# Set-up reordered around the folded keys, and layer-norm statistics for two tiles at once, in a fused cross-attention and feed-forward kernel

**Profiler page.** The page is one execution under the profiler, slowest core; times in us unless marked ns, Lnnn a source line. Parts: engine busy times, 40 slices in busy tenths (PEclk is TensorE's granted clock), DMA queues, the critical chain, the costliest instruction groups (busy, mean ns, idle before and its releaser), DMA issues.

```text
span 155.7 us, 3233 instructions
## 1 busy us (share of the span) xinstructions
PE 134.4 (86%) x940; PEld 105.8 (68%) x940; DVE 134.3 (86%) x374; ACT 117.7 (76%) x390; POOL 109.9 (71%) x156
## 2 busy tenths in 40 slices
PE   5994996997999989999995999678499998999772
PEld 5883965876999989999995878224246443544561
DVE  0169999998799989998999978999998999999982
ACT  3039497768999979999997797777629878887740
POOL 7046378665977699999988773479957778886420
PEclk9999999999999999999999999999959999999999
DMA  4999999300000000000000000033374546664422
GB/s 120 279 383 365 397 354 377 123 0 4 2 0 0 0 4 0 0 2 4 0 0 2 4 0 0 0 67 67 67 117 104 122 103 136 134 139 102 101 69 99
DMA packets 22065, 14.98 MB, mean 96 GB/s; under 512 B 14305, under 2 KB 20642, under 8 KB 22050
## 3 DMA queue, kind: packets, MB, share of 16 engines
q1 hardware_dynamic: 21842, 14.68, 33.8%
q10 hardware_dynamic: 208, 0.12, 0.3%
HBM read 9.29 MB, written 2.10 MB: 73 GB/s over the span
## 4 chain that ended last, share of the span: by engine, by line
DVE 37%; PE 31%; issue 13%; ACT 9%; DMA 4%; POOL 2%; POOLq 1%; SPq 1%; ACTq 0%; DVEq 0%
PE bank L981 11%; PE bank L953 10%; DVE h_sb L809 7%; DVE h_amax L814 4%; DMA wv_sb<-wv 4%; ACT expd L471 4%; PE bank L966 4%; DVE x_sb L840 3%; DVE neg_max L614 2%; DVE a_lo L768 2%; DVE h_step L820 2%; DVE bw_hi L641 2%; DVE bw_lo L643 2%; PE bank L1092 2%; DVE pt_lo L634 2%
## 5 line engine op out<-in xcount | busy, mean ns | idle before, releaser
L471 ACT ACTIVATE expd<-bank,exp_bias,rstd 128x77 f32<-128x77 f32 x128 | 51.2, 433 | 3.0 <-DVE exp_bias L624 3.0
L1058 PE MATMUL bank<-w_q,xq_t 128*128 128x512 bf16 x128 | 33.3, 389 | 2.3 <-DVE h_sb L809 2.0
L471 ACT ACTIVATION_READ_ACCUMULATOR expd<-bank,exp_bias,rstd 128x1 f32 x128 | 28.5, 223 | 0.0
L379 POOL TENSOR_SCALAR h_rounded<-h_sb,h_mul 128x1024 f32<-128x1024 f32 (+1 forms) x16 | 17.6, 1102 | 13.6 <-DVE h_mul L827 13.5
L523 ACT ACTIVATE g_relu<-bank 128x512 f32<-128x512 f32 x32 | 19.0, 595 | 10.2 <-PE bank L1058 10.0
L981 PE MATMUL bank<-bw_hi,pt_hi 128*128 128x256 f32 x80 | 20.4, 290 | 2.8 <-DVE x_sb L649 1.6
L809 DVE TENSOR_TENSOR h_sb<-bank,g_sq 128x512 f32<-128x512 f32 x32 | 21.8, 680 | 0.6 <-ACT g_sq L529 0.6
L529 ACT ACTIVATE g_sq<-g_relu 128x512 f32<-128x512 f32 x32 | 20.2, 630 | 1.2
L326 POOL TENSOR_TENSOR probs<-expd,inv_sum 128x512 f32<-128x512 f32 x16 | 16.9, 1056 | 5.7 <-DVE inv_sum L629 5.7
L1058 PEld LDWEIGHTS bank<-w_q,xq_t 128*128 128x128 bf16 x128 | 11.9, 100 | 12.6 <-issue 2.7
L981 PE MATMUL bank<-bw_lo,pt_hi 128*128 128x256 f32 x80 | 19.8, 283 | 0.0
(11 more groups left out here) (105 smaller groups left out, 301.3 us busy)
## 6 DMA issues: line engine op xcount, KB each, us to landing
xt_sb<-x_t SPq DMA_DIRECT2D x4, 512.0 KB, 10.0
x_sb<-x SPq DMA_DIRECT2D x8, 256.0 KB, 9.8
out<-x_sb SPq DMA_DIRECT2D x16, 128.0 KB, 1.9
w_sb<-wg_t SPq DMA_DIRECT2D x1, 1024.0 KB, 9.6
w_sb<-wu_t SPq DMA_DIRECT2D x1, 1024.0 KB, 12.5
w_sb<-wd_t SPq DMA_DIRECT2D x1, 1024.0 KB, 14.3
wq_sb<-wq_t SPq DMA_DIRECT2D x1, 512.0 KB, 5.9
wo_sb<-wo SPq DMA_DIRECT2D x1, 512.0 KB
```

The source lines that it names most:

```text
L379: pool.tensor_scalar(h_rounded[:, u, 0:n], h_sb[:, u, 0:n], h_mul[:, u:u + 1], MAGIC, ALU.mult, ALU.add).then_inc(hr_done, 1)
L471: last = act.activation(expd[:, u, h * CTX:(h + 1) * CTX], ps[:, col:col + CTX], ACT.Exp, bias=exp_bias[:, u, h:h + 1], scale=rstd[:, bass ...
L1058: last = pe.matmul(ff_place(t, f)[m], xq_t[:, u, k, :], w_q[:, 2 * m + k, f * HF:(f + 1) * HF], start=(k == 0), stop=(k == KD - 1))
```

**Old kernel.**

| | us |
|---|---|
| time, median of 3 runs (lowest to highest) | 156.47 (155.92 to 157.43) |
| the profiled execution's own time | 157.56 |
| its span | 155.7 |
| PE busy (TensorE) | 134.4 (86%) |
| DVE busy (VectorE) | 134.3 (86%) |
| ACT busy (ScalarE) | 117.7 (76%) |
| POOL busy (GpSimd) | 109.9 (71%) |

**Computes.**

```python
# x (2, 1024, 256), ctx (2, 77, 192), FF width 1024, all float32
q = (layernorm(x) @ Wq).reshape(B, N, 8, 64)
k = (ctx @ Wk).reshape(B, 77, 8, 64);  v = (ctx @ Wv).reshape(B, 77, 8, 64)
attn = softmax(einsum('bihd,bjhd->bhij', q, k) * 64 ** -0.5)
x = x + einsum('bhij,bjhd->bihd', attn, v).reshape(B, N, 512) @ Wo + bo

# act_quant: round(x * 127 / max|x|) back to x's scale, per row
# weight_quant: clip(round(w / mean|w|), -1, 1) * mean|w|
n = layernorm(x)
g, u = act_quant(n) @ weight_quant(w_gate).T, act_quant(n) @ weight_quant(w_up).T
h = square(relu(g)) * u
x = x + act_quant(h) @ weight_quant(w_down).T
```

**Change tried.**

- Loads: Wo, its bias and the first tiles of x are loaded ahead of w_gate rather than w_gate ahead of them.
- TensorE: V is projected in two halves, one before and one after the products that give A.
- Evicting V: all eight copies are ScalarE's and stand after the copies of A's high part. Before, ScalarE did four ahead of A and VectorE four.
- Weight sums: the mean of w_up is summed by ScalarE between its steps 0 and 1, and no longer by VectorE between the maxima of tiles 0 and 1.
- Statistics: one `bn_stats` runs over two tiles whose elements alternate. Its statistics of the even and of the odd elements are those of the two tiles, so `bn_aggr` is gone. Centring and the row maxima of the second layer norm are done for two tiles at once, at every second step.
- The negated maxima of the scores are written to unused columns of a PSUM bank and read from there.

```diff
         probs = sb("probs", [P, 2, PAD])
         pt_hi = sb("pt_hi", [P, PT, P], F32R)
         pt_lo = sb("pt_lo", [P, PT, P], F32R)
-        neg_max = sb("neg_max", [P, 2, H])
         exp_sum = sb("exp_sum", [P, 2, H])
         inv_sum = sb("inv_sum", [P, 2, H])
         exp_bias = sb("exp_bias", [P, 2, H])
 
-        stats = sb("stats", [P, TILES, 6])
-        mv = sb("mv", [P, TILES, 2])
+        stats = sb("stats", [P, TILES, 3])
         var_eps = sb("var_eps", [P, TILES])
         rstd = sb("rstd", [P, TILES])
-        stats2 = sb("stats2", [P, 2, 6])
-        mv2 = sb("mv2", [P, TILES, 2])
+        stats2 = sb("stats2", [P, TILES, 3])
         var_eps2 = sb("var_eps2", [P, TILES])
         rstd2 = sb("rstd2", [P, TILES])
 
...
         bank = [stack.enter_context(nc.psum_tensor(f"bank{n}", [P, 512], F32)) for n in range(8)]
 
 
+        neg_max = [bank[2 * u][:, HALF:HALF + H] for u in range(2)]
         pt_ps = (bank[4][:, 0:3 * P], bank[5][:, 0:2 * P])
         PT_CUT = (slice(0, 3), slice(3, PT))
         ht_ps = {LAST - 2: bank[0][:, :].bitcast(F16), LAST - 1: bank[1][:, :].bitcast(F16)}
...
             sp.dma_start(wq_sb[:, :, :], wq_t.rearrange("(c p) n -> p c n", p=P)).then_inc(q_in, 16)
             sp.dma_start(wv_sb[:, :, :], wv.rearrange("(c p) n -> p c n", p=PC)).then_inc(v_in, 16)
             load_xt(0)
-            load_w(0, wg_t)
             load_x(0)
             sp.dma_start(wo_sb[:, :, :], wo.rearrange("(c p) n -> p c n", p=P)).then_inc(o_in, 16)
             sp.dma_start(bo_sb[:, :], bo.rearrange("(a n) -> a n", a=1)).then_inc(o_in, 16)
+            load_w(0, wg_t)
             load_w(1, wu_t)
             load_xt(1)
             load_x(1)
...
                 pool.tensor_tensor(xt_lo[:, t % RING, :, :], xt_sb[:, t, :, :], xt_hi[:, t % RING, :, :].bitcast(F32),
                                    ALU.subtract).then_inc(xt_lo_done, 1)
 
-            def centre(t):
-
-                one = bass.ds(t, 1)
-                pool.wait_ge(agg2_done, t + 1)
-                pool.tensor_tensor(xc_sb[:, one, :], x_sb[:, one, :],
-                                   mv2[:, one, 0:1].to_broadcast([P, 1, D]),
+            def centre(pair):
+
+                both = slice(2 * pair, 2 * pair + 2)
+                pool.wait_ge(stats2_done, pair + 1)
+                pool.tensor_tensor(xc_sb[:, both, :], x_sb[:, both, :],
+                                   stats2[:, both, 1:2].to_broadcast([P, 2, D]),
                                    ALU.subtract).then_inc(xc_done, 1)
 
             def invert_std2(half):
...
                 normalise(t, u)
                 for ahead in SPLIT_IN[t]:
                     split_x(ahead)
-                if after(t, 2):
-                    centre(t - 2)
+                if t % 2 and after(t, 3):
+                    centre((t - 3) // 2)
 
             SPLIT_IN = ((7, 8), (), (9, 10), (11, 12), (13,), (), (14,), (), (), (), (), (15,), (), (), (), ())
             for t in range(4):
...
 
                 act.wait_ge(w_in[n], 16)
                 if n:
-                    act.wait_ge(w_abs_done, 1)
+                    act.wait_ge(w_abs_done, n)
                 act.activation(h_rounded[:, :, :].rearrange("p u f -> p (u f)"), w_sb[:, 2 * n:2 * n + 2, :].rearrange("p c n -> p (c n)"),
                                ACT.Abs, accum_out=w_sum[:, n:n + 1]).then_inc(w_abs_done, 1)
 
...
                            ACT.Copy).then_inc(k_copied, 1)
             act.activation(kv_t[:, 3, :], bank[7][:, 0:B * CTX], ACT.Copy).then_inc(k_copied, 1)
 
-            act.wait_ge(v_done, 1)
-            act.wait_ge(v_zeroed, 1)
-            for e in range(2):
-                for place, ps in v_blocks(0, e):
-                    act.activation(place, ps, ACT.Copy).then_inc(v_copied, 1)
             for g in range(AG):
                 c, ps, heads = a_place(g)
                 act.wait_ge(a_done, g + 1)
...
                                ps[:, 0:2 * B * CTX].rearrange("p (h b j) -> p h b j", h=2, b=B),
                                ACT.Copy).then_inc(a_hi_done, 1)
 
+            act.wait_ge(v_zeroed, 1)
+            for n in range(2):
+                act.wait_ge(v_done, n + 1)
+                for e in range(2):
+                    for place, ps in v_blocks(n, e):
+                        act.activation(place, ps, ACT.Copy).then_inc(v_copied, 1)
             sum_w(0)
             exps(0, 0)
             exps(1, 1)
             step(0, 0)
+            sum_w(1)
             step(1, 1)
             sum_w(2)
             step(2, 0)
...
         def _(dve):
             def ln_stats(g):
 
-                for t in range(g * XG, (g + 1) * XG):
-                    tile_stats(t)
+                for pair in range(g * XG // 2, (g + 1) * XG // 2):
+                    pair_stats(pair)
                 gather_stats(g)
 
-            def tile_stats(t):
-
-                if t % XG == 0:
-                    dve.wait_ge(x_in[t // XG], 16 * B)
-                dve.bn_stats(stats[:, t, :], x_sb[:, t, :]).then_inc(stats_done, 1)
+            def pair_stats(pair):
+
+                both = slice(2 * pair, 2 * pair + 2)
+                if pair % (XG // 2) == 0:
+                    dve.wait_ge(x_in[2 * pair // XG], 16 * B)
+                dve.bn_stats(stats[:, both, :].rearrange("p t s -> p (t s)"),
+                             x_sb[:, both, :].rearrange("p t d -> p d t")).then_inc(stats_done, 1)
 
             def gather_stats(g):
-                for t in range(g * XG, (g + 1) * XG):
-                    dve.wait_ge(stats_done, t + 1)
-                    dve.bn_aggr(mv[:, t, :], stats[:, t, :]).then_inc(mv_done, 1)
-                dve.wait_ge(mv_done, (g + 1) * XG)
-                dve.tensor_scalar(var_eps[:, g * XG:(g + 1) * XG], mv[:, g * XG:(g + 1) * XG, 1], LN_EPS, None,
-                                  ALU.add).then_inc(ve_done, 1)
+                dve.wait_ge(stats_done, (g + 1) * XG // 2)
+                dve.tensor_scalar(var_eps[:, g * XG:(g + 1) * XG], stats[:, g * XG:(g + 1) * XG, 2], 1.0 / D, LN_EPS,
+                                  ALU.mult, ALU.add).then_inc(ve_done, 1)
 
             def centre_q():
 
...
                 if after(t, 2):
                     dve.wait_ge(exp_done, t - 1)
                 for n in range(2):
-                    last = dve.tensor_reduce(neg_max[:, u, n * H // 2:(n + 1) * H // 2],
+                    last = dve.tensor_reduce(neg_max[u][:, n * H // 2:(n + 1) * H // 2],
                                              bank[2 * u + n][:, 0:HALF].rearrange("p (h j) -> p h j", j=CTX),
                                              AX_X, ALU.max, negate=True)
                 last.then_inc(max_done, 1)
...
                 dve.wait_ge(max_done, t + 1)
                 if isinstance(t, int) and t % XG == 0:
                     dve.wait_ge(rstd_done, t // XG + 1)
-                dve.tensor_scalar(exp_bias[:, u, :], neg_max[:, u, :], rstd[:, bass.ds(t, 1)], None,
+                dve.tensor_scalar(exp_bias[:, u, :], neg_max[u], rstd[:, bass.ds(t, 1)], None,
                                   ALU.mult).then_inc(bias_done, 1)
 
             def invert(t, u):
...
                 dve.tensor_tensor(x_sb[:, one, :], x_sb[:, one, :], bank[7][:, 0:D].unsqueeze(1),
                                   ALU.add).then_inc(x1_done, 1)
 
-            def residual_stats(t, u):
-                dve.wait_ge(x1_done, t + 1)
-                dve.bn_stats(stats2[:, u, :].unsqueeze(1), x_sb[:, bass.ds(t, 1), :]).then_inc(stats2_done, 1)
-
-            def aggregate(t, u):
-                dve.wait_ge(stats2_done, t + 1)
-                dve.bn_aggr(mv2[:, bass.ds(t, 1), :].rearrange("p a b -> p (a b)"), stats2[:, u, :]
-                            ).then_inc(agg2_done, 1)
+            def residual_stats(pair):
+                both = slice(2 * pair, 2 * pair + 2)
+                dve.wait_ge(x1_done, 2 * pair + 2)
+                dve.bn_stats(stats2[:, both, :].rearrange("p t s -> p (t s)"),
+                             x_sb[:, both, :].rearrange("p t d -> p d t")).then_inc(stats2_done, 1)
 
             def add_eps(half):
                 tiles = slice(half * PER_BATCH, (half + 1) * PER_BATCH)
-                dve.wait_ge(agg2_done, (half + 1) * PER_BATCH)
-                dve.tensor_scalar(var_eps2[:, tiles], mv2[:, tiles, 1], LN_EPS, None, ALU.add).then_inc(ve2_done, 1)
-
-            def magnitude(t):
-
-                one = bass.ds(t, 1)
-                dve.wait_ge(xc_done, t + 1)
-                dve.tensor_reduce(x_amax[:, one], xc_sb[:, one, :], AX_X, ALU.max,
+                dve.wait_ge(stats2_done, (half + 1) * PER_BATCH // 2)
+                dve.tensor_scalar(var_eps2[:, tiles], stats2[:, tiles, 2], 1.0 / D, LN_EPS, ALU.mult,
+                                  ALU.add).then_inc(ve2_done, 1)
+
+            def magnitude(pair):
+
+                both = slice(2 * pair, 2 * pair + 2)
+                dve.wait_ge(xc_done, pair + 1)
```

(59 more changed lines are left out.)

**Effect.** The kernel now needs 2.7% less time.

Both kernels were measured in four runs each. The changed kernel took 152.86 us (median; 151.99 to 155.22), the kernel before 156.83 us (155.92 to 157.43). The ratio is 0.9725, with a 95% interval from 0.9665 to 0.9786: 2.1 to 3.4% faster. Measured again beside the experiments, it was 152.26 us against 157.22, ratio 0.969 (0.9626 to 0.9753). Medians are of all runs, while ratios and their intervals leave out the disturbed ones, so that a ratio is not always the quotient of the medians beside it.

What follows compares the result with a forecast made beforehand. The set-up's chain, mostly VectorE's, bounds until about 32 us, then TensorE to about 75 us, then VectorE's stream. Gains of 2.3 us by step 2 and 0.9 us in the loop sum to 3.2 us: 153.4 us, range 151.9 to 155.8.

Steps and rivals of the forecast that it cites:

- The set-up term: Set-up, up to the start of step 2: of 3.8 us removed from the chain, about 2.3 us gained.
- The step that failed in it: Set-up: the exponentials of tile 0 bind before VectorE does, so about 2.3 of 3.8 us is gained.
- ScalarE's added work: Set-up: four more evictions, about 1 us, and a sum like one of 1.91 us, mostly fitting into ScalarE's idle time.
- The loop term: Attention loop, about 76 to 100 us, where VectorE leads: shared statistics save some 0.25 us a tile, about 0.9 us.
- the maxima in PSUM: Attention loop: negated maxima kept in PSUM, counted as zero gain.
- as estimated (0.7): Attention loop: one statistics instruction over two tiles takes 0.7 us in place of 1.17 us.
- The strongest way to the other side: Set-up: w_gate lands later, ScalarE's first sum begins near 17.6 us, exponentials start 0.9 us late: 158.0 us.

**Why the prediction was right in its time, and where it went wrong.**

The forecast was 153.4 us, faster by about 2%; 152.86 us was measured against 156.83, and 152.26 us against 157.22 when measured again. The direction was right and the time close. Its sum had two terms, 2.3 us in the set-up and 0.9 us in the attention loop, and the way to each was partly wrong. (The two make 3.2 us, which off the 156.47 us known then is 153.3 and not 153.4.) In the profiles the terms measured 2.33 and 1.95 us. That the median of four runs fell within 0.6 us of the forecast is partly luck: one of the four was disturbed (155.22 us), and the others took 151.99 to 153.37 us.

**The main cause.** Two things of like size made the kernel faster. The reordered set-up starts step 2 of the attention loop at 36.0 us instead of 38.3; the kernel with the set-up's part alone took 155.04 us against 157.22 (ratio 0.9877). And VectorE's stream in the loop was freed of waits for GpSimd and of work: the time from step 2 to step 13 fell from 48.00 to 46.05 us, and the kernel with that part alone took 155.4 us (ratio 0.9824). Of these 1.95 us, 1.68 stand between steps 12 and 13, where TensorE had waited 1.61 us for VectorE and no longer does.

**The set-up term, 2.3 us, was right in size, in profiles where a load came early.** Step 2 began 2.33 us sooner. V's second half did move behind A, the first scores began near 14 us instead of 15.7, the weight sum of 2.19 us left VectorE's chain, and TensorE's steps kept their length behind it (41.69 us from step 2 to step 12, 41.96 before). But in two other profiles with the new set-up and the full clock there, a load of x transposed landed near 20.0 and 20.3 us instead of 18.7, and step 2 began at 37.3 and 37.6 us: 0.8 to 1.0 us sooner than before, not 2.3.

**The step that failed in it: which wait ends last then.** The prediction said that ScalarE's exponentials of tile 0 would set the start of step 0 once VectorE did not. They ended in time for VectorE to take the reciprocals of their sums at 20.47 us, but the probabilities, which are made with these, began only at 22.22 us. What bound was GpSimd, busy with splits of x that had waited for a load of x transposed; the load landed at 18.7 us (19.2 us in the profile of the kernel before, and 18.8 us in another profile with the old load order); the same bytes stand ahead of it in either order. The kernel before had slack there: these reciprocals came at 23.35 us, and GpSimd stood idle for 0.90 us until then. With the probabilities of tile 0 put ahead of the splits that wait for the load, step 0 began at 22.8 us instead of 23.7, but the splits then held up step 1, step 2 gained only 0.2 us, and the kernel was no faster (152.77 us). The new order also makes the kernel feel when the load lands: it did so between 18.5 and 20.3 us in profiles of kernels with this load order, and the start of step 0 followed, 23.5 to 25.3 us. Why it landed early or late is open: the order was the same.

**ScalarE's added work fitted, as predicted.** The added weight sum, 1.96 us, went into the stretch where ScalarE had idled 2.19 us, and at step 2 ScalarE still waited 0.67 us for TensorE.

**The loop term, 0.9 us, was half of what came, because the maxima in PSUM were counted as zero.** That is the mis-sized step: the term measured 1.95 us. Its place was right, in the stretch from about 76 us on where VectorE leads. With the maxima put back into SBUF and nothing else changed, the time from step 2 to step 13 was 48.20 us instead of 46.05. (The whole kernel took 155.62 us, 3.4 us more; in its profile another 1.57 us had arisen before step 2, where the load of x transposed had landed 1.57 us later.) The scaling of a tile's maxima works on only eight values in each partition. Reading SBUF, it took 0.23 us when GpSimd was idle and up to 1.14 us when it met a GpSimd instruction on SBUF, and it ended within 0.05 us of that instruction in the longest cases. Reading PSUM, it took 0.23 us each time, beside a GpSimd instruction or not. That contention is the cause, and not a dearer SBUF, is shown by the run that kept the maxima in SBUF and used the form of the same multiplication that also writes a sum: 0.22 us each time, 46.08 us from step 2 to step 13, and 152.35 us in all.

The Trainium skill, "SBUF — State Buffer", section "Who interferes with whom", has the rule behind this: VectorE in a mode that uses two ports and GpSimd take one shared pair of ports in turn, each for a whole instruction, and `tensor_scalar` can enter such a mode, but not the form that also writes its accumulator. The traces agree in both halves, with 1.14 us for the plain form and 0.22 us for the other beside the same 1.13 us rounding of a weight. By the Trainium skill, "VectorE: DVE Perf Modes", section "Why PSUM operands drop a tier", an operand in PSUM rules that mode out; the 0.23 us beside a 1.12 us rounding agrees.

**What pairing was worth depended on the maxima.** One statistics instruction over two tiles took 0.704 us, as estimated (0.7), in place of 1.17. With the maxima in PSUM, taking two tiles at once shortened the time from step 2 to step 13 by 0.93 us (46.98 to 46.05), the 0.9 of the prediction; with them in SBUF it brought nothing (47.93 to 48.20). In that last kernel other short VectorE operations met GpSimd as well: one on 128 x 8 values took 1.10 us, against 0.23 us in the changed kernel and 0.65 us before. In the kernel before, the clipping of a weight at step 12 took 1.26 us beside GpSimd's rounding of the next one, against 0.41 us in the changed kernel. That a change in the stream moves such operations into or out of GpSimd's long instructions is argued from these rows and not shown; no run changed their place alone.

**The strongest way to the other side did not come.** The prediction's case for a slower kernel was that w_gate, now loaded behind 1 MB more, would hold up ScalarE's first weight sum until 17.6 us. It began at 15.13 us instead of 14.85: the eight evictions ahead of it ran until 15.1 us, and in one profile the load of w_gate is seen to land at that time. In no profile with this load order did the sum begin more than 0.15 us after those evictions ended.

**Behind the attention loop** the prediction had no gain. The profiles differ by 1.1 us there, of which 0.7 us goes with a lower granted clock (0.79) in the profile of the kernel before. Some 0.3 us are the change's: where no round of the feed-forward loop was lengthened, the time from step 13 to the last output was 65.4 to 65.5 us in three profiles with statistics for two tiles, and 65.7 and 65.8 us in the two with statistics tile by tile.

**What to carry to other kernels.**

When the chain that sets a stage is shortened, look for what comes right behind it on every other engine, a load and the in-order stream that waits for it too: that, and not the work removed, sets the gain. When a very short VectorE operation has a mean time well above its shortest (0.41 against 0.23 us here), look whether its long instances end with a GpSimd instruction; if they do, let it read from PSUM, or try the form that also writes a sum, before its arithmetic is trimmed. Judge changes to one stream together: halves that brought nothing and 0.95 us alone brought 1.9 us together here. And when whole times of two kernels are compared, look first whether the same load landed at the same time in both.

**What the runs showed of the hardware.**

- An operation on 128 x 8 values that took 0.22 to 0.23 us alone took 1.14 us beside a GpSimd instruction of 1.13 us on SBUF, five times as long for the same work.
- With a sum output that instruction took 0.22 us in all 16 instances, whatever GpSimd did, for an accumulator read of 0.08 us more.
- `bn_stats` over two interleaved tiles of 256 values took 0.704 us where one tile took 0.416 us, and made the aggregation (0.17 us a tile) unnecessary.
- In the first profile of the changed kernel TensorE had waited 2.78 us for the probabilities of tile 0, and from about 26.5 to 30 us the granted clock was at half; the scores of tile 3 took 2.46 us instead of 1.68. With the maxima put back into SBUF the wait was as long in the profile (2.76 us), yet those scores took 1.68 us: the same wait does not always cost the clock.
- The same load, in the same order of loads, landed between 18.5 and 20.3 us from one profile to the next.
